# A graph network's gather sweeps: the indices come by SyncE's DMAs in place of GpSimd's copies

## The edit

`idx_slot` becomes `idx_rec`, which holds whole records. For each half SyncE waits until the slot's gathers of the round before have landed and until its previous index DMA has landed, and then moves the half's records from `rec` to the slots by a DMA; the first 32 tiles of a sweep come in one DMA (L0h1's from HBM). GpSimd has no copies any more and issues a half's 8 gathers in a row, behind a wait for the DMA. Where SyncE has other work in a sweep (`rel_rows`, `rows_out`, `values_out`), the index DMAs stand between it; in L0h1, L0h2 and L3 they have loops of their own.

```diff
-        idx_slot = sb("idx_slot", [P, U], i32)
+        idx_rec = sb("idx_rec", [P, U * RW[0]], i32)
+        idx_slots = [idx_rec[:, 0:U * RW[o]].bitcast(f32).rearrange("p (t w) -> p t w", w=RW[o]) for o in (0, 1)]
...
+        def indices_loaded(name, m):
+            return (rounds[name] * (HALVES - S4 + 1) + m - S4 + 2) * 16
...
+            def indices(name, i, h):
+                o = int(name not in ("L0h1", "L0h2"))
+                sp.wait_ge(s_gath[h], (rounds[name] * G + i) * HU * 16)
+                sp.sem_inc(s_gate, 1)
+                sp.wait_ge(ph("indices"), indices_loaded(name, half_no(i, h) - 1))
+                sp.sem_inc(s_gate, 1)
+                sp.dma_start(idx_slots[o][:, h * HU:(h + 1) * HU, :].rearrange("p t w -> p (t w)"),
+                             rec[o][:, :, :].rearrange("p t w -> p (t w)")[:, ds((i * U + h * HU) * RW[o], HU * RW[o])]).then_inc(ph("indices"), 16)
+
+            def first_indices(name):
+                o = int(name not in ("L0h1", "L0h2"))
+                for h in range(S4):
+                    sp.wait_ge(s_gath[h], rounds[name] * G * HU * 16)
+                sp.wait_ge(ph("indices"), indices_loaded(name, S4 - 2))
+                sp.dma_start(idx_slots[o], rec[o][:, 0:U, :]).then_inc(ph("indices"), 16)
+
+            def later_indices(name):
+                with sp.Fori(1, G) as i:
+                    for h in range(S4):
+                        indices(name, i, h)
+
+            def indices_ahead(name, i, h):
+                if h >= 2:
+                    indices(name, i + 1, h - 2)
+                elif not isinstance(i, int) or i:
+                    indices(name, i, h + 2)
...
             records_back(0)
+            sp.dma_start(idx_slots[0].rearrange("p t w -> p (t w)"), rec_dram[0].rearrange("(p t) w -> p (t w)", p=P)[:, 0:U * RW[0]]).then_inc(ph("indices"), 16)
             rel_rows_out(0)
+            sp.wait_ge(s_rec, 16)
+            later_indices("L0h1")
+            first_indices("L0h2")
...
-            with sp.Fori(1, G) as i:
+                    indices("L2D", 1, h - 2)
+            with sp.Fori(1, G - 1) as i:
                 for h in range(S4):
                     rel_row_l2d(i, h)
                     values_out(*((i, h - 2) if h >= 2 else (i - 1, h + 2)))
+                    indices_ahead("L2D", i, h)
...
-                def slots(i, h, again):
-                    if again:
-                        pool.wait_ge(s_gath[h], (r * G + i) * HU * 16)
-                        pool.sem_inc(s_gate, 1)
-                    nc.gpsimd.tensor_copy(idx_slot[:, h * HU:(h + 1) * HU],
-                                          rec[o][:, tiles_of(i, h), 0].bitcast(i32)).then_inc(ph("indices"), 1)
...
-                            bass.IndirectOffsetOnAxis(ap=idx_slot[:, h * HU + k:h * HU + k + 1], axis=0)).then_inc(s_gath[h], 16)
-
-                def half(i, h, nxt, again):
-                    gate(ph("indices"), r * G * S4 + half_no(i, h) + 1)
+                            bass.IndirectOffsetOnAxis(ap=idx_rec[:, (h * HU + k) * RW[o]:(h * HU + k) * RW[o] + 1], axis=0)).then_inc(s_gath[h], 16)
+
+                def half(i, h):
+                    gate(ph("indices"), indices_loaded(name, S4 - 1 if isinstance(i, int) and i == 0 else half_no(i, h)))
...
-                    fetch(h, range(0, QU))
-                    if nxt:
-                        slots(*nxt, again)
-                    fetch(h, range(QU, HU))
-
-                slots(0, 0, r > 0)
+                    fetch(h, range(HU))
+
                 for stored, n in ready:
                     gate(stored, n)
...
+                inner_in_loop(pool, half)
```

More of the change, by code:

```diff
@@ L606, in rel_rows, with rel_row @@
                 sp.sem_inc(used, 2)
-                with sp.Fori(0, G) as i:
-                    for h in range(S4):
-                        sp.wait_ge(used, rel_rounds[name] * G * S4 + half_no(i, h) + 1)
-                        rows_h = relT_dram[o][tiles_of(i, h), :].rearrange("t e -> (t e)")
-                        sp.dma_start(relB[:, h % 2, :], rows_h.partition_broadcast(P)).then_inc(s_relB[h % 2], 16)
+                def rel_row(i, h):
+                    sp.wait_ge(used, rel_rounds[name] * G * S4 + half_no(i, h) + 1)
+                    rows_h = relT_dram[o][tiles_of(i, h), :].rearrange("t e -> (t e)")
+                    sp.dma_start(relB[:, h % 2, :], rows_h.partition_broadcast(P)).then_inc(s_relB[h % 2], 16)
+                for h in range(S4):
+                    rel_row(0, h)
+                    indices_ahead(name, 0, h)
+                with sp.Fori(1, G - 1) as i:
+                    for h in range(S4):
+                        rel_row(i, h)
+                        indices_ahead(name, i, h)
+                for h in range(S4):
+                    rel_row(G - 1, h)
+                    if h < 2:
+                        indices_ahead(name, G - 1, h)
             def target_rows(i, h, used):
@@ L629, in _ @@
                 target_rows(0, h, False)
+            later_indices("L0h2")
             sp.wait_ge(ph("n1_done"), 1)
@@ L644, in _ @@
             rel_rows_out(1)
+            sp.wait_ge(ph("rel_ready"), 2)
+            first_indices("L1C")
             for g in range(NS):
@@ L649, in _ @@
             rel_rows("L1C", 1)
+            first_indices("L2A")
             sp.wait_ge(ph("kept"), KEPT["L1C"])
@@ L678, in _ @@
                     rows_out(0, h - 2)
-            with sp.Fori(1, G) as i:
+                    indices("L2A", 1, h - 2)
+            with sp.Fori(1, G - 1) as i:
                 for h in range(S4):
@@ L682, in _ @@
                     rows_out(*((i, h - 2) if h >= 2 else (i - 1, h + 2)))
+                    indices_ahead("L2A", i, h)
+            for h in range(S4):
+                rel_row_l2a(G - 1, h)
+                rows_out(*((G - 1, h - 2) if h >= 2 else (G - 2, h + 2)))
+                if h < 2:
+                    indices_ahead("L2A", G - 1, h)
             for h in (2, 3):
@@ L688, in _ @@
                 rows_in(0, h)
+            first_indices("L2D")
             sp.wait_ge(ph("scored"), SCORED["L2A"])
@@ L744, in _ @@
                     values_out(*((i, h - 2) if h >= 2 else (i - 1, h + 2)))
+                    indices_ahead("L2D", i, h)
+            for h in range(S4):
+                rel_row_l2d(G - 1, h)
+                values_out(*((G - 1, h - 2) if h >= 2 else (G - 2, h + 2)))
+                if h < 2:
+                    indices_ahead("L2D", G - 1, h)
             for h in (2, 3):
@@ L753, in _ @@
                     values_in(i, h)
+            first_indices("L3")
             for i in range(CH):
@@ L757, in _ @@
                 sp.dma_start(table_rows(t_h3, i), msg_all[:, i * CB:(i + 1) * CB, :]).then_inc(ph("node_rows"), 16)
+            later_indices("L3")
             for i in range(CH):
```

## The program it belongs to

```python
edge_index = jnp.stack([src, dst])
h = relu(layernorm(x)); x = x + L0(h, edge_index, edge_weight)   # two hops of agg = segment_sum(w * v[col], row)
h = relu(layernorm(x)); x = x + L1(h, edge_index)                # alpha = softmax by row; segment_sum(alpha * xl[row], col)
h = relu(layernorm(x)); x = x + L2(h, edge_index)                # two transformer convs: q[dst], k[src], v[src], softmax by dst
h = relu(layernorm(x)); x = x + L3(h, edge_index)                # segment_sum(msg_src[src], dst), then a matmul
```

## The kernel as it stood

| | |
|---|---|
| time, median of 3 runs | 5068.86 us (5068.32 to 5070.28) |
| the profiled execution's own time | 5070.1 us |
| its span | 5068.1 us |
| GpSimd (POOL) busy | 3216.4 us, 63% |
| TensorE (PE) busy | 3118.8 us, 62% |
| VectorE (DVE) busy | 2722.4 us, 54% |
| ScalarE (ACT) busy | 1004.1 us, 20% |
| GpSimd's queue, share of the 16 DMA engines | 19.2%, 118112 packets |
| SyncE's queue, share of the 16 DMA engines | 18.1%, 175056 packets |
| share of the chain that ended last | POOL 35%, issue 25%, PE 15%, DVE 13% |

### Its profile

The page is one execution under the profiler, slowest core; times in us unless marked ns, Lnnn a source line. Parts: engine busy times, 40 slices in busy tenths (PEclk is TensorE's granted clock), DMA queues, the critical chain, the costliest instruction groups (busy, mean ns, idle before and its releaser), DMA issues.

```text
span 5068.1 us, 72036 instructions
## 1 busy us (share of the span) xinstructions
PE 3118.8 (62%) x16862; PEld 2278.6 (45%) x16868; DVE 2722.4 (54%) x6744; ACT 1004.1 (20%) x3383; POOL 3216.4 (63%) x3618
## 2 busy tenths in 40 slices
PE   6665578784777552344457877588966664633333
PEld 5454466563555452244433333375544443533333
DVE  8667533334545467333349988873166667961111
ACT  2333300000000163000014555372000002630000
POOL 2777777775777771777747777461167771027775
PEclk8555566765666565555679999699987766865565
DMA  2212222223111252333334444352279996722223
GB/s 66 69 30 55 59 52 52 52 51 39 26 26 26 14 87 55 67 81 80 83 58 124 131 126 127 81 161 65 96 264 337 337 331 192 265 82 52 52 52 52
DMA packets 293246, 514.03 MB, mean 101 GB/s; under 512 B 83818, under 2 KB 168672, under 8 KB 286408
## 3 DMA queue, kind: packets, MB, share of 16 engines
q0 software_dynamic: 118112, 235.59, 19.2%
q1 hardware_dynamic: 175056, 277.55, 18.1%
HBM read 410.51 MB, written 102.38 MB: 101 GB/s over the span
## 4 chain that ended last, share of the span: by engine, by line
POOL 35%; issue 25%; PE 15%; DVE 13%; ACT 5%; DMA 4%; DVEq 1%; POOLq 1%; SPq 1%; ACTq 0%; PEldq 0%
POOL work L866 32%; PE ps L2506 3%; PE ps L2546 2%; DMA work<-dloT_by_src 2%; DVE acc L1698 2%; ACT work L1883 2%; PE ps L2144 1%; PE ps L2140 1%; ACT work L2089 1%; POOL acc L866 1%; PE ps L2290 1%; POOL idx_slot L860 1%; POOL rec_by_src L804 1%; DVE ps L1767 1%; PE ps L2577 1%
## 5 line engine op out<-in xcount | busy, mean ns | idle before, releaser
L866 POOL DMA_INDIRECT work<-t_h,idx_slot x832 | 800.0, 962 | 549.9 <-DMA t_h<-acc 307.6
L866 POOL DMA_INDIRECT work<-t_v,idx_slot x832 | 800.6, 962 | 269.6 <-issue 221.8
L2200 PE MATMUL ps<-work 128*128 128x128 f32 (+1 forms) x2496 | 637.6, 414 | 497.3 <-DMA work<-t_h,idx_slot 326.4
L2200 PEld LDWEIGHTS ps<-work 128*128 128x128 f32 x2496 | 530.9, 302 | 543.2 <-issue 543.2
L866 POOL DMA_INDIRECT work<-t_xl,idx_slot x416 | 409.2, 984 | 124.8 <-issue 111.0
L2474 PE MATMUL ps<-big,work 128*128 x832 | 408.1, 642 | 109.0 <-DVE work L1366 67.0
L804 POOL DMA_INDIRECT rec_by_src<-sc_rec_s,sc_idx x392 | 392.4, 1001 | 113.3 <-issue 104.3
L2546 PE MATMUL ps<-big,work 128*128 x832 | 321.2, 545 | 192.9 <-DVE aS L1760 103.2
L1175 DVE TENSOR_SCALAR big<-iota_f,big 128x128 f32<-128x128 f32 x264 | 79.8, 302 | 539.8 <-PE ps L2219 538.6
L866 POOL DMA_INDIRECT work<-t_kv,idx_slot x208 | 201.3, 968 | 256.3 <-DMA t_kv<-big 174.3
L2546 PEld LDWEIGHTS ps<-big,work 128*128 128x128 f32 x832 | 210.0, 271 | 303.6 <-issue 268.0
(11 more groups left out here) (519 smaller groups left out, 6547.0 us busy)
## 6 DMA issues: line engine op xcount, KB each, us to landing
work<-rows_of_v_by_position SPq DMA_DIRECT2D x52, 1024.0 KB
work<-relT_by_dst SPq DMA_DIRECT2D x156, 256.0 KB, 3.5
rows_of_h_by_position<-work SPq DMA_DIRECT2D x52, 512.0 KB
work<-rows_of_h_by_position SPq DMA_DIRECT2D x52, 512.0 KB
rows_of_v_by_position<-work SPq DMA_DIRECT2D x26, 1024.0 KB
rows_of_v_by_position<-acc SPq DMA_DIRECT2D x26, 1024.0 KB
work<-t_v,idx_slot POOLq DMA_INDIRECT x832
work<-dloT_by_src SPq DMA_DIRECT2D x52, 256.0 KB
```

The lines of the kernel that those rows point to most:

```text
L866: nc.gpsimd.indirect_dma_start(to, None, table, bass.IndirectOffsetOnAxis(ap=idx_slot[:, h * HU + k:h * HU + k + 1], axis=0)).then_inc(s_g ...
L2200: ins = M.matmul(psum_blocks[:, ds(b, 1), 0:width], oh[:, s, :], ring[:, h * HU + k, 0:width].unsqueeze(1), start=False, stop=False)
```

## Forecast, written ahead of the run

GpSimd's issue of indirect DMAs was taken to bound most gather sweeps; 260 copies at 0.05 to 0.08 us made 13 to 21 us, less a few for L2D and sweep starts, giving 5054 us, range 5042 to 5068.

## On the chip

Change in run time: -0.52%.

The changed kernel took 5041.06 us, median of 6 runs (5031.92 to 5051.93), beside 5068.23 us for the kernel before, measured next to it (5066.39 to 5070.28). The ratio is 0.9948, 95% interval 0.9936 to 0.996, which is 20 to 32 us.

What follows compares the result with a forecast made beforehand.

Steps and rivals of the forecast that it cites:

- the direction: Whole kernel: faster by over 0.2% given chance 0.64, within 0.2% 0.23, slower by over 0.2% 0.13.
- The price of a copy: GpSimd's gather issue: a copy of 0.19 us mostly hides in the issue's 0.30 and costs 0.05 to 0.08 us a half.
- the five sweeps that the forecast counted: All gather sweeps but L2A, taken as paced by GpSimd, with 5 x 52 = 260 copies.
- the deduction from the sum: A few us taken off the 13 to 21 us for L2D, and a few for sweep starts.
- the forecast's 260 copies: Copies in five of six sweeps, 52 each, at 0.05 to 0.08 us: 13 to 21 us gained.
- a few us for L2D: Taken off the gain in L2D, because its transfers keep the DMA engines at 0.92 of their time.
- a few for sweep starts: Taken off the gain at sweep starts, because the first indices now come by a DMA.
- L2A was left out of the sum: Sweep L2A was held to go at its consumer's pace, so its copies were not counted.
- L1C was counted as a gain: L1C's 416 gathers started over 539.0 us, 1.30 us each, with no room beyond the issue, so GpSimd paces it.
- TensorE's 497.0 us of waits: TensorE's sums waited 497.0 us for gathers, cited as showing GpSimd on the path.

## Review

### Why the direction was right and the size wrong

**The main cause.** The gain is GpSimd's copies leaving the issue path of the gathers. With the copies put back into a tile that nobody reads, and SyncE's index DMAs kept, the kernel took 5063.99 us, 0.9999 of the kernel before (0.9989 to 1.0008); the change as made is 0.9948 (0.9936 to 0.996). The gain went with the copies. Slots as wide as the changed kernel's gave nothing without the rest of the change (1.0001).

**The price of a copy was read rightly, at its upper end.** The forecast held that a copy of 0.19 us mostly hides in the 0.30 us that GpSimd needs between two gathers anyway and costs 0.05 to 0.08 us. The lower figure counts only the step across the copy; the step behind it is longer too, and both are paid. In the five sweeps that the forecast counted, the median steps at these two places were 1.31 and 1.27 us with a copy and 1.25 without, 0.08 us together. In L3, the steadiest sweep, 416 gathers took 522.2 us with 52 copies and 518.1 without: 4.1 us, 0.079 us each. L0h1 gave 4.1 us, L0h2 5.6 and L2D 4.5, which is 0.08 to 0.11 a copy. Two copies in a row made the step across them 1.42 to 1.43 us: the second cost 0.12, as a copy would that finds less to hide in.

**The step that failed is the deduction from the sum.** At 0.08 us the forecast's 260 copies make 21 us. It put 13 to 21, and took off a few us for L2D, whose transfers keep the DMA engines busy, and a few for sweep starts, where the first indices come by a DMA; that left 14. Neither deduction showed in the runs. L2D took 560.1, 562.1 and 562.6 us in three traces with one copy a half, and 555.6 and 557.7 in the two without copies there that fetch the same rows as those three (558.6 and 561.6 where every round fetches the first 32 tiles' rows). The first gather of L0h1 began 6.4 us behind the end of the last scatter after the change, 6.6 before it, and the pauses ahead of the later sweeps were at most 0.5 us longer than the longest of two traces without index DMAs. The DMAs had no price that can be told from zero: adding them to a kernel that has the copies gave the ratio 0.9999, and a kernel that fetches the rows of a sweep's first 32 tiles in every round has 0.9871 without the later ones and 0.9879 with them. They are issued 28 to 30 us ahead of the gathers that need them (medians of five sweeps; 23 in L2D), and GpSimd waited for none of the later ones.

**L2A was left out of the sum, as a sweep at its consumer's pace.** The trace of the kernel before shows GpSimd idle for over 0.35 us only once between its 416 gathers there (4.2 us), and a second copy in each half made it 4.7 us longer than one (543.4 against 538.7). So GpSimd's steps pace L2A too; it gave 1.6 us in the two profiles.

**A term was missing.** The scatters ahead of the first sweep were not in the sum. Their steps went from 1.27 to 1.26 us, over 392 scatters some 4 us, and the first gather came at 612.7 us in place of 616.6. Their code is the same. It came at 616.1 to 617.5 us in the four traces with copies in every sweep, and at 612.1 to 614.0 us in the four with none before L3, so the difference belongs to the change; why copies in the later loops make a scatter 10 ns longer was not found.

**L1C was counted as a gain and showed none.** TensorE's 497.0 us of waits, which the forecast set beside L1C, lie in L0h2 and L3. L1C took 538.9 us before, 546.3 after. Its steps at the copies' places did fall to 1.25 us, but its gathers themselves lasted longer: what they took beyond 0.94 us each adds up to 18.1 us before and 29.8 after. The eleventh gather of a round took 1.99 us in 8 of the 13 rounds of the changed kernel and in none of the kernel before; it did so in 8 with the copies back as well, and in 2 to 5 in the five other kernels. So it does not come with the missing copies, and L1C varies by 8 us between traces (538.9 to 546.7). The timeline of all engines in L1C of the changed kernel:

```profile
2135.66 1.22 DVE L1626 TENSOR_TENSOR work<-work,zE 128x1024 f32<-128x1024 f32 x1
2135.71 1.99 POOL L927 DMA_INDIRECT work<-t_xl,idx_rec  x1 [0.30 <-issue]
...
2137.02 0.48 DVE L1417 TENSOR_SCALAR work<-work,pidx 128x1024 bf16<-128x1024 bf16 x1
...
2304.10 1.27 DVE L1626 TENSOR_TENSOR work<-work,zE 128x1024 f32<-128x1024 f32 x1
2304.12 0.94 POOL L927 DMA_INDIRECT work<-t_xl,idx_rec  x1 [0.30 <-issue]
```

The first gather ends at 2137.70 us, 0.20 us behind VectorE's second operation, after two of them had run beside it. It had started 0.05 us behind the first of them. In the later round the same gather started 0.02 us behind, took 0.94 us, and VectorE's operation took 1.27 in place of 1.22. The Trainium skill, "SBUF — State Buffer", section "Who interferes with whom", says that VectorE holds a port pair shared with GpSimd through some of its operations, and that whichever comes second waits for the whole instruction. The trace agrees in this place (1.99 us in place of 0.94); no run here moved VectorE's work to test it. Where the gathers fall against VectorE's work would then decide what L1C gains, which the sum by steps cannot see.

**The sum, put together.** The two profiles differ by 28.7 us: 12.5 in the six sweeps, 3.9 ahead of the first, and 12.4 in the pauses between sweeps and behind the last. The pauses do not belong to the change: they add up to 1233.7 us in the trace of the kernel before, but to 1225.2 and 1220.6 with the copies back and with wide slots, and to 1221.2 in the changed kernel. The six sweeps, in turn, took 3217.9 us in the trace of the kernel before, less than the 3228.9 and 3224.3 in those two, and 3205.4 in the changed kernel. So the sweeps gained 12.5 to 23.5 us and the scatters' earlier end 3.4 to 4.8, depending on the trace; the measured times say 20 to 32. An estimate from the median steps, 0.08 us for 52 copies in each of six sweeps, with 4 us for the scatters, is some 29.

**The range was too narrow.** The changed kernel's own runs spread over 20 us, from 5031.92 to 5051.93, while the kernel before had stayed within 4 us beside them; in 19 other runs it spread over 13 us (5056.63 to 5069.71). That the median fell 1 us outside the range is within this spread; that the gain was twice the forecast is not.

### What to carry to other kernels

A short instruction between two instructions of a paced queue costs what the step between them grows by, not its own duration: compare the starts across it with the starts elsewhere (1.30 and 1.28 against 1.25 us), and multiply by the count where the queue sets the pace. Deduct for a side effect only if a row shows it; moving small copies to a queue, asked for 23 to 30 us ahead, had no price that could be measured here, even where the DMA engines were busy 0.93 of the time. When one trace seems to show gains in stretches that the change does not touch, look at the same stretches in a second trace of the old kind before explaining them.

### What was not expected of the hardware

Fetching the same rows in every round made the changed kernel 0.7 to 0.8% faster (4997.45 us without the later index DMAs and 5001.2 with them; 0.9871 and 0.9879 of the kernel before, where the change alone gives 0.9948), with as many gathers of the same size. GpSimd's pace did not change; the last gather of L0h1 landed 2.7 us after its issue in place of 7.6, and the pauses at the ends of sweeps shrank with it. Whether the repetition did it or the particular rows, no run tells apart. An experiment that fixes indices to save traffic therefore measures the rows as well, and needs a control that fixes the rows and keeps the traffic.

The second surprise is the scatters' 10 ns, told above: here an instruction changed its duration by 1% when other loops of the same engine changed, and over hundreds of them it counted.
